# The first group's keys and queries loaded in halves, with its first maxima taken over the first half of the keys

## The diff under test

The stores of the first half of keys and queries are issued after group 18 of the experts is kept, not after group 19. The first group's load is cut in two: `load_half(0)` is issued after group 20 is kept, `load_half(1)` after the last group, and the loads of the other three head groups of batch 0 are issued when the second half has landed. In the first attention group the first four steps take queries 0 to 511 against keys 0 to 511, the next four the same queries against keys 512 to 1023; the last eight steps go by the old order. TensorE's first half step waits for the storing of the experts' turned rows and for the sorting, and no longer for the last expert results, which the second half step waits for. The addition of the first four gathered tiles of batch 1 moves from ahead of the attention steps to behind the fourth of them.

```diff
+def max_place(s):
+
+    G, kk = divmod(s + AHEAD, STEPS)
+    if G == 0 and kk < TPB:
+        return kk % TPK, kk // TPK
+    return divmod(kk, 2)
...
+        def slot_loaded(b, g):
+
+            return 32 * (b + (g == 0))
+
...
                 if b and task == 0:
                     for g in range(NG):
-                        sp.wait_ge(G_(f"loaded{g}"), 32 * b)
+                        sp.wait_ge(G_(f"loaded{g}"), slot_loaded(b, g))
...
+            def load_half(u):
+
+                sp.wait_ge(*((G_("loaded0"), 32) if u else (G_("frame_ready"), 32)))
+                sp.wait_ge(G_("stored_k"), 32 * (u + 1))
+                sp.wait_ge(G_("stored_q"), 32 * (u + 1))
+                for q, tile in enumerate((Kf, Qf)):
+                    sp.dma_start(tile[:, u * BLK:(u + 1) * BLK], kq[q][0:P, u * BLK:(u + 1) * BLK]
+                                 ).then_inc(G_("loaded0"), 16)
+
             def load_slot(b, g):
 
-                if b == 0 and g == 0:
-                    sp.wait_ge(G_("frame_ready"), 32)
...
-                    if f == 0 and m in (20, 22):
-                        for task in (m - 20, m - 19):
+                    if f == 0 and m in (19, 22):
+                        for task in ((0, 1), (2, 3))[m // 22]:
                             store_parts(0, task)
+                    if f == 0 and m == 21:
+                        load_half(0)
                 keep_lines(f, B - 1, RGROUPS - 1)
                 if f == 0:
-                    for g in range(NG):
+                    load_half(1)
+                    sp.wait_ge(G_("loaded0"), 64)
+                    for g in range(1, NG):
                         load_slot(0, g)
...
-                if f == 0:
-                    add_results(0, 1, 0)
...
             def maxima(s, i):
 
-                t, th = divmod((s + AHEAD) % STEPS, 2)
+                t, th = max_place(s)
...
-                if s - STEP0 == 5:
-                    add_results(0, 1, 1)
+                if s - STEP0 in (3, 5):
+                    add_results(0, 1, (s - STEP0) // 5)
...
             def first_pass(s, i):
 
                 G, kk = divmod(s + AHEAD, STEPS)
-                t, th = divmod(kk, 2)
-                if kk == 0 and i == 0:
-                    pe.wait_ge(G_(f"loaded{G % NG}"), 32 * (G // NG + 1))
+                t, th = max_place(s)
+                if i == 0 and (kk == 0 or G == 0 and kk == TPK):
+                    b, g = divmod(G, NG)
+                    pe.wait_ge(G_(f"loaded{g}"), slot_loaded(b + 1, g) if G or kk else 32)
...
             experts(0)
+            pe.wait_ge(G_("lines_stored"), RGROUPS * B)
+            pe.wait_ge(G_("dest_ready"), B)
+            first_pass(STEP0, 0)
+            fill_for_max(STEP0)
             pe.wait_ge(G_("rlp_done"), PAIRS * B)
             pe.wait_ge(G_("yg_stored"), RGROUPS * B)
+            first_pass(STEP0, 1)
             pe.wait_ge(G_("qkp_taken"), 4)
-            first_pass(STEP0, 0)
-            fill_for_max(STEP0)
-            first_pass(STEP0, 1)
             for s in range(STEP0, LATE):
```

## The program it belongs to

```python
x = L0_attn_a_x                                   # (4, 1024, 128)
x = x + _L0_attn_a_ref(_layernorm(x), ...)
x = x + _L0_ffn_ref(_layernorm(x), router_w, w1, w2)      # 8 experts, the best 2 of each row
x = x + _L0_attn_b_ref(_layernorm(x), Wq, bq, Wk, bk, Wv, bv, Wo, bo)
x = x + _L0_ffn_ref(_layernorm(x), router_w, w1, w2)

# inside _L0_attn_b_ref
scores = jnp.einsum('bhsd,bhtd->bhst', q, k) / jnp.sqrt(jnp.asarray(D, x.dtype))
w = jax.nn.softmax(scores, axis=-1)
o = jnp.einsum('bhst,bhtd->bhsd', w, v)
```

## Where the time went without the edit

| | before |
|---|---|
| median of three runs | 1103.66 us (1101.62 to 1105.91) |
| profiled execution, its own time | 1099.18 us |
| its span in the profile | 1097.4 us |
| TensorE matmul busy | 922.2 us (84%) |
| VectorE busy | 890.4 us (81%) |
| ScalarE busy | 732.3 us (67%) |
| GpSimd busy | 477.9 us (44%) |
| maxima (TENSOR_REDUCE), 512 times | 589.2 us, 1214 ns each |

### One profiled run, no edit

How to read it: one execution, slowest core, us unless ns; L and a number is a source line. 1 busy time by engine, 2 the same in 40 slices (tenths; PEclk the granted TensorE clock), 3 DMA queues, 4 the chain that set the end, 5 groups by cost and what they waited for, 6 DMA issues and landing times.

```text
span 1097.4 us, 23130 instructions
## 1 busy us (share of the span) xinstructions
PE 922.2 (84%) x8466; PEld 524.6 (48%) x8466; DVE 890.4 (81%) x1870; ACT 732.3 (67%) x1453; POOL 477.9 (44%) x703
## 2 busy tenths in 40 slices
PE   2862889855899999999999999999999999999650
PEld 1352889852334434443444443443444434699650
DVE  6478768639999999999989999989999994578342
ACT  3232355430599989889887989887889998645320
POOL 3026676655655556116501416631411211526674
PEclk9865899975699999999999999999999998999885
DMA  7351445472100222100221200131110001246452
GB/s 242 108 175 46 131 124 167 136 266 101 42 18 5 78 82 82 42 3 5 73 87 42 85 8 10 66 108 46 54 45 8 15 8 51 73 117 169 139 152 66
DMA packets 96497, 89.80 MB, mean 82 GB/s; under 512 B 17021, under 2 KB 79616, under 8 KB 96258
## 3 DMA queue, kind: packets, MB, share of 16 engines
q1 hardware_dynamic: 88194, 71.54, 20.6%
q0 software_dynamic: 8192, 16.79, 5.3%
HBM read 44.98 MB, written 43.25 MB: 80 GB/s over the span
## 4 chain that ended last, share of the span: by engine, by line
PE 37%; DVE 32%; POOL 10%; issue 8%; ACT 6%; DMA 5%; SPq 1%; DVEq 0%; POOLq 0%; ACTq 0%
DVE mxp L1710 23%; PE acc L2223 12%; PE six L2182 8%; POOL xs L644 4%; ACT PB L1195 3%; POOL hbs L653 3%; PE misc L2182 3%; PE six L2012 2%; DMA hbs<-yd,dest 1%; PE six L2195 1%; PE six L2144 1%; PE acc L2207 1%; PE six L1948 1%; DMA SC<-yd,dest 1%; ACT SC L1182 1%
## 5 line engine op out<-in xcount | busy, mean ns | idle before, releaser
L1710 DVE TENSOR_REDUCE mxp<-six 128x2 f32<-128x1024 f32 x512 | 589.2, 1214 | 26.6 <-PE six L2195 25.4
L1195 ACT ACTIVATE PB<-six 128x512 f32<-128x512 f32 x688 | 388.7, 598 | 52.3 <-PE six L2182 29.2
L2223 PE MATMUL acc<-PB,Vg 128*32 128x256 f32 x3920 | 316.2, 394 | 15.0 <-ACT SC L1182 15.0
L2195 PE MATMUL six<-K,Q 32*128 32x512 f32 x1024 | 265.3, 517 | 27.3 <-DVE mxp L1710 16.8
L2182 PE MATMUL six<-Q,K 32*128 32x512 f32 x688 | 275.5, 503 | 0.0
L1195 ACT ACTIVATE PB<-misc 128x512 f32<-128x512 f32 x336 | 201.0, 598 | 58.3 <-PE misc L2182 39.3
L2182 PEld LDWEIGHTS six<-Q,K 32*128 32x128 f32 x688 | 110.9, 185 | 150.1 <-ACT PB L1195 82.7
L2182 PE MATMUL misc<-Q,K 32*128 32x512 f32 x336 | 168.4, 501 | 0.0
L644 POOL DMA_INDIRECT xs<-hbs,dest x128 | 127.0, 992 | 77.7 <-DVE dest L1520 40.4
L2223 PEld LDWEIGHTS acc<-PB,Vg 128*32 128x32 f32 x3920 | 78.3, 108 | 134.2 <-issue 79.3
L1086 ACT ACTIVATE PB<-PB 128x512 f32<-128x512 f32 x96 | 58.6, 612 | 101.2 <-DVE PB L1548 100.1
(11 more groups left out here) (328 smaller groups left out, 988.8 us busy)
## 6 DMA issues: line engine op xcount, KB each, us to landing
yd<-PB SPq DMA_DIRECT2D x40, 256.0 KB
kq<-parts SPq DMA_DIRECT2D x16, 512.0 KB, 2.9
K<-kq SPq DMA_DIRECT2D x16, 512.0 KB, 3.7
Q<-kq SPq DMA_DIRECT2D x16, 512.0 KB, 4.6
xs<-turned SPq DMA_DIRECT2D x4, 1472.0 KB, 12.1
K<-xs SPq DMA_DIRECT2D x20, 256.0 KB, 4.5
Q<-xs SPq DMA_DIRECT2D x20, 256.0 KB, 4.0
kq<-parts SPq DMA_DIRECT2D x16, 256.0 KB, 3.5
```

What stands on the lines that cost most here:

```text
L1195: act.activation(PB[:, s % 3, j, :], scores, ACT.Exp).then_inc(G_("act_taken"), 1)
L1710: dve.reduce_max(dst, taken_slot("max", s, i).rearrange("p (a n) -> p a n", a=2), AX.X).then_inc(G_("max_taken"), 1)
L2195: ins = pe.matmul(slot[:, c * BLK:(c + 1) * BLK], Q[rows, G % NG, t * P:(t + 1) * P], K[rows, G % NG, th * BLK:(th + 1) * BLK], start=True ...
L2223: ins = pe.matmul(acc[RB * j:RB * (j + 1), n], Vg[:, G % 2, t, j, :], PB[:, s % 3, j, n], start=(t == 0 and half == 0), stop=(t == TPB - 1 ...
```

## A guess before measuring

The prediction took a wait, not an engine, to bound the kernel: the store and load of keys and queries after the experts. 10.2 - 2.3 = 7.9 us saved, 1103.7 - 7.9 = 1095.8 us, 8 times in 10 between 1090 and 1101.

## Measured

Change in run time: -0.68%.

| | before | after |
|---|---|---|
| median of 20 runs each, same chip | 1103.18 us | 1092.72 us |
| ratio to before, 95% interval | | 0.9932 [0.9907, 0.9957] |
| profiled execution, its span | 1097.4 us | 1095.0 us |
| maxima (TENSOR_REDUCE), 512 times | 589.2 us, 1214 ns each | 590.6 us, 1214 ns each |

By the ratio the change saves 7.5 us of 1103.2 (interval 4.7 to 10.3); the ratio leaves out executions in the chip's slower state, the medians do not. That is 0.68%, and 1103.18 x 0.9932 = 1095.7 us.

The account below looks back on a forecast made before the run.

Parts of the forecast that it names:

- the sum: For the whole kernel: 10.2 us of earlier maxima less 2.3 us of addition, 7.9 us saved, giving 1095.8 us.
- the maxima starting 10.2 us earlier: At the first attention group: VectorE's first maxima start near 235.6 instead of 245.87, 10.2 us earlier.
- the first half is stored two groups earlier: During the experts: first half stored two groups earlier, load asked for at about 225.6, in place near 231 to 232.
- the addition that now stands between the half steps: On VectorE's path in the first attention group: adding results, formerly hidden in the wait, costs 2.3 us.
- the second half of the keys needed near 248 us: After the first eight maxima, some 10.5 us: second half first needed near 248, its load landed by about 243.
- no new wait follows: After the first half steps: the second half's load lands before it is needed, so no new wait appears.
- the later steps move as a whole: In the attention after the first maxima: later steps, whose chain starts there, all shift together.
- the low granted clock at the start of the exponentials: TensorE at 0.50 some 27 us longer into the attention: up to 13 us lost, about 1109 us; slower given 0.07.
- a us or two: At the start of the exponentials: TensorE's low clock shifts with the rest, worth this much either way.

Follow-up runs that it names:

- the second comparison: The changed kernel itself, unaltered, run again beside the kernel before and traced a second time: ratio 0.9951 [0.992, 0.9981] over 12 runs.

## Afterwards

### Why the prediction was right

The main cause: the change takes away the wait for the first group's keys and queries. In the kernel before TensorE had nothing to do for 10.24 us after the experts, and the first maxima followed the last expert result after 11.0 us; in the changed kernel they follow after 0.4 us. The scores for the first exponential come 38.4 and 38.9 us behind the last expert result in two traces, where they came 48.0 us behind it before (38.43, 38.88 and 48.04 with two decimals): a lead of 9.6 and 9.2 us, of which the time shows 7.5 us (4.7 to 10.3) in the first comparison and 5.4 us (2.1 to 8.8) in the second. Two experiments bear the cause out from both sides. With the first half's load put back behind the last store, and everything else of the change kept, TensorE waited 7.26 us for the queries, the lead at the first exponential shrank to 0.7 us, and the ratio was 0.9967 [0.9929, 1.0006]. With the wait made 11.4 us longer in the kernel before, by loading the first group last, the first exponential came 11.4 us later and the time grew by 15 us (9 to 21).

That 1095.8 us was forecast and 1103.18 x 0.9932 = 1095.7 us measured is luck in its last digits: the interval is 3 us wide to either side, the second comparison gives 5.4 us in place of 7.5, and the sum was off in two places that partly cancel, as the points show.

Point by point:

- The prediction had the maxima starting 10.2 us earlier, because the first half's load is asked for before the experts end: 10.6 us measured against the last expert result, so the mechanism and the size are right. It said that the first half is stored two groups earlier; the change moves that store by one group (behind group 18 in place of 19).
- It took 2.3 us off for the addition that now stands between the half steps, and forecast 7.9 us in all. The lead at the first exponential is 9.2 to 9.6 us, since something is won back that the sum did not have: after the wait the kernel before did its first value projections at the granted clock 0.50 (the 1.2 GHz level), 2.08 us for eight matmuls, and its first eight maxima took 10.5 us; without the wait the same eight matmuls take 1.16 us and the first eight maxima run through in 9.14 us. In the time less is left, 7.5 and 5.4 us in the two comparisons.
- It had the second half of the keys needed near 248 us and landed by 243, so 5 us to spare. In the trace it had landed by 240.07 and TensorE wanted it at 241.08, about 1 us. It landed as forecast (experts ended 2.4 us earlier in this trace), but it was wanted some 5 us sooner: TensorE forms the scores of the fifth step while VectorE is still at the maxima of the fourth, and the addition stands behind those. VectorE took those scores up only at 244.20, so a landing up to some 2 us later would not yet have held it up. No wait followed, but the margin was overrated.
- It said that no new wait follows. A new limit did follow: the second addition of gathered rows starts at 248.92, when GpSimd's last gather of that batch has landed after 5.79 us, and VectorE finished its maxima only about 0.1 us before; in the second trace VectorE idled 0.52 us for it. The chain of waits now runs through GpSimd's split and gather where it ran through the store and the load. So maxima any faster would have been held up here.
- It said that the later steps move as a whole. They do, once the first accumulator copy (the end of the first eight steps of exponentials) is reached: measured from the last expert result, that copy comes 2.5 us earlier than before in the first trace of the changed kernel and 9.4 us earlier in the second, and the seventh copy, some 118 us on, again 2.5 and 9.4 us.
- It named the low granted clock at the start of the exponentials as the way to a slower kernel, up to 13 us if it lasted 27 us longer, and otherwise priced it at a us or two. That smaller size was too small, and what it gave as the reason, the earlier start, does not decide it. In the two traces of the changed kernel TensorE worked 30 us and 10 us at 0.50 from the first exponential's scores on (10 us in the kernel before), and the first accumulator copy came 31.7 and 24.3 us after them: 7.4 us of difference between two executions of one program. The Trainium skill says of this, in "TensorE: Matmul & The Clock Gate", Part 1: "the default state is throttled, and activity releases the throttle." By that rule, extra matmuls that nothing reads, put between the first maxima and the first exponential so that TensorE is busy there, should have kept the clock up. In the changed kernel the trace agrees for part of the maxima: the clock rose to 1.00 about 247 us, with TensorE busy 8.00 of 8.00 us from 238 to 246 us, and held to about 275 us, where it was 0.50 without them. It disagrees for what follows: the clock fell to 0.50 about 2.6 us after the exponentials had begun, though since the rise TensorE had not waited longer than 0.64 us at a time, and stayed low for 34 us with TensorE busy.

What stays open: with the addition put back ahead of the maxima the first exponential came 5.9 us later than in the changed kernel, and the time was the same (0.9928 [0.9883, 0.9973]); the interval is too wide to say whether that move pays. Why the clock falls, and when it comes back once the exponentials run, was not settled. The gain in the time is 2 to 4 us below the lead at the first exponential; executions with a long low clock, as in the first trace, would account for it, but how often they come was not measured. That the loads of the other groups go behind the second half was not tried alone, nor was the new order of the maxima.

### What to carry to other kernels

When an engine waits for a round trip through memory between two stages, look for the part of the next stage that needs only what was finished first, and let the load be asked for as soon as that part is stored; what counts is the gap between the last work of the one stage and the first of the other, and lengthening that gap on purpose shows whether it is on the path. Before pricing the gain, find the next thing that the freed engine will meet: here a gather landed just as it was wanted. And a gain of a few us is smaller than what one execution's clock can give or take (the changed kernel took 1085.1 us at a mean granted clock of 0.922 and 1101.2 us at 0.905), so read the lead at marks in the trace and the gain from many runs.

### What the runs showed of the hardware

- The granted clock fell without a pause of TensorE. With extra matmuls that nothing reads put between the first maxima and the first exponential, in the changed kernel and in the kernel before, it went from 1.00 to 0.50 about 2.5 us after the first scores for the exponentials; since the clock had last come back TensorE had not waited longer than 0.64 us at a time in the changed kernel and 0.27 us in the kernel before, and it was busy 1.45 and 1.73 of 2.00 us in the stretch of the fall. The clock came back 34 us later, with TensorE busy all but 0.08 us of the time from 2 us after the fall on.
- How long the clock stays low differs between executions of one program: from the first exponential's scores on, TensorE worked 30 us at 0.50 in one execution of the changed kernel and 10 us in another, busy without a gap behind the first 2 us in both.
- The time from the first exponential's scores to the first accumulator copy follows the length of the low clock in that stretch: 24.3 to 24.9 us with 10 or 11 us at 0.50 (four traces), 26.5 us with 16 us, 31.7 us with 30 us, 32.3 and 32.5 us with 34 us. So 20 us more at 0.50 cost some 7 us there, less than half; once the clock was back, VectorE was the one that was busy throughout besides TensorE (7.00 of 7.00 us from 283 to 290 us in the second trace of the changed kernel, 4.90 at the low clock in the first).
- By the chain of waits a load of 512 KB of queries took 5.80 us from its issue when the other groups' loads followed it (the kernel before), and 5.26 us when nothing followed (the kernel before with the first group loaded last). In these two traces the crowding was worth 0.5 us.
